# Block sums held in pairs of one accumulator bank, and transposed rows in two banks by turns

## The chip, the cores and the metric

The kernel runs on one core of one Trainium2 chip. The metric is the device time of one execution in microseconds (us), the lower the better. The profiler took one execution of the kernel; the times of other executions are given beside it.

## The reference

Sixteen samples `x` of 128 tokens by 128 features pass four layers; in all of them an index of the sample picks the weights. What matters here is the second layer, a mixture of experts, and the fourth, which takes its sum:

```python
# layer 1 of 0..3: norm over features, norm over tokens, scale and shift by sample, then
probs = softmax(h_flat @ router_w)
gates, idx = top_k(probs, 2);  gates = gates / gates.sum(-1)
hid  = relu(einsum('nd,edf->nef', h_flat, exp_w1) + exp_b1)      # 8 experts, 128 -> 512
eout = einsum('nef,efd->ned', hid, exp_w2) + exp_b2              # 512 -> 128
x = x + einsum('ned,ne->nd', eout, combine)                      # combine holds the two gates
# layer 2 rotates pairs of features by angles of the sample
# layer 3: down to 32, gelu, the sample's expert matrix, up to 128, residual, norm
```

## The kernel before, in words

Only the two experts that a token picked are computed. The 16 samples are two halves of eight. In each half the 2 x 1024 token rows are sorted by expert into 23 blocks of 128 slots, so that a block has one expert; there are `NBLK` = 46 blocks, and `BL` = 23 of them in a half.

A block n goes through five steps. POOL gathers its 128 rows from DRAM into `got` (`gather`). PE transposes two blocks at a time into the bank `got_bank` (`rows_T`), and ACT copies the pair into `gotT` (`transposed`, L707). PE multiplies by the expert's `exp_w1` (`blk_up`), ACT adds the bias and takes relu into `hid` (`hidden`, L718). PE multiplies by `exp_w2` into the bank `y_bank(n)` (`blk_down`), and DVE adds the expert's `exp_b2` on the way to `y_blk` (`add_b2`, L1409). SP stores `y_blk` to DRAM (`store_y`), and POOL later fetches each token's two rows back (`fetch_row`, L518). All matrix products are in float32; a line of the profile that says L790 is the helper `mm`, through which all of PE's products pass.

The order of work is written out by hand for each engine: a loop over k runs on PE, ACT, DVE and SP, and every engine keeps to its own order. In step k PE does `blk_up(k)`, `blk_down(k-2)`, and for odd k the transposes of blocks k+3 and k+4. DVE does `add_b2(k-1)`, loads the expert's number of the next block into a register (`b2_of`, L1545: a load, an address operation and a bounds check), and then a piece of other work that the table of `if s == ...` puts there, s being k+1. Among these pieces are:

- k = 2 to 4: statistics (`row_stats`) and factors (`film_factors`) of the samples of the second half; POOL raises to a power between the two (`power`, L492); ACT then applies the factors (`film_h`, in its steps k = 5 and 6), and PE computes the routing logits of both groups in step k = 7 (`route`).
- k = 6 to 14: the sorting of the second half (`top2`, `count_blocks`, `sort_slots`, `hot_blocks`, `hot_slots` in two parts, `block_experts`, `sources`). PE multiplies the result of `hot_slots` in steps 13 and 14 (`inverse`), and `sources` releases the second half's gathers on POOL.
- k = 36 and 37: `combine(0, ...)`, which adds the gated rows of the first four samples; PE waits for them in step 39 (`l3_T(0)`).
- k = 41 to 46: `stats3(0)` and `centred3(0)`, `combine(1, ...)`, and `scaled3(0)`, all of the fourth layer.

The waits that the change touches: `blk_down(n)` waits until block n-2 has been added (`v_y`), since the two banks 3 and 4 are used by turns; `add_b2(n)` waits for block n's product (`p_y`) and, from block 8 on, for the store that last read its place in `y_blk`; `rows_T` waits until ACT has copied the pair before out of bank 0 (`a_gT`). After the loop POOL waits for all stores (`stored(1)`) and fetches the rows of the last eight samples one by one.

Of the kernel before, what the change touches and what calls it, by code (L numbers as in the profile page):

```python
# [13 lines left out]
P = 128  # L14
# [14 lines left out]
def conditional_layers_kernel(nc, x, ids3, l0_wi, l0_wo, l0_rows, small_in, exp_w1, exp_w2, exp_b2,  # L29
                              l3_w, l3_rows, out, small_sizes, subjects):  # L30
    NB, S, D = x.shape
# [8 lines left out]
    NG = NB // GS  # L40
# [7 lines left out]
    NBLK = HALVES * BL  # L48
    MT = E3 + 2
    W0_SLOTS = 6  # L50
    RING, YRING, TRING, WRING, HRING = 16, 8, 4, 8, 3
# [15 lines left out]
    with ExitStack() as ctx:  # L67
# [9 lines left out]
        ident = sb("ident", [P, P])  # L77
# [217 lines left out]
        a_hrow = sem("a_hrow")  # L295
# [65 lines left out]
        rank_in = lambda h: (logit_bank, inv_bank)[h][:, P:P + RANK]  # L361
        rank_all = lambda h: (logit_bank, inv_bank)[h][:, P + RANK:P + 2 * RANK]
        hid_bank = lambda n: (bank[1], bank[2], bank[6])[n % 3]
        y_bank = lambda n: bank[3 + n % 2][:, 0:D]
        got_bank = bank[0][:, 0:2 * P]
        m3_bank = (bank[0], bank[1], bank[2], bank[7])
        pro = bank[7]
        q_se, q_h1, q_h2, q_s1, q_ga, q_be, q_bo = (pro[:, NB * i:NB * (i + 1)] for i in range(7))
# [231 lines left out]
        def _(act):  # L600
# [101 lines left out]
            def transposed(first, past):  # L702
                act.wait_ge(p_gT, turned(first))
                if first >= TRING:
                    act.wait_ge(p_u, first - TRING + 2)
                i, n = first % TRING, past - first
                a_.activation(gotT[:, i:i + n, :], got_bank[:, (first % 2) * P:(first % 2 + n) * P]  # L707
                              .rearrange("p (i s) -> p i s", i=n), ACT.Copy).then_inc(a_gT, 1)

            def block_expert(n):  # L710
# [75 lines left out]
        def _(pe):  # L786
# [166 lines left out]
            keep_warm(4, bank[6], ident[:])  # L953

            def rows_T(first, past):
                if first >= 1:
                    pe.wait_ge(a_gT, turned(first) - 1)
                for n in range(first, past):
                    pe.wait_ge(gat[n % RING], 16 * (n // RING + 1))
                    last = t_.transpose(got_bank[:, (n % 2) * P:(n % 2 + 1) * P], got[:, n % RING, :], ident[:])  # L960
                last.then_inc(p_gT, 1)

            def blk_up(n):
# [8 lines left out]

            def blk_down(n, e):
                pe.wait_ge(a_hid, n + 1)
                if n >= 2:
                    pe.wait_ge(v_y, n - 1)
                for c in range(FC):
                    last = mm(y_bank(n), hid[:, n % HRING, c, :],
                              w2[:, bass.ds(e, 1), c, :].rearrange("p o d -> p (o d)"),
                              start=(c == 0), stop=(c == FC - 1))  # L980
                last.then_inc(p_y, 1)
# [53 lines left out]
            for k in range(NBLK + BEHIND):  # L1035
                if k == BEHIND:
                    pe.wait_ge(v_l0, NG)
                    pe.wait_ge(l_w2, 16 * E1)
                if k == BL + BEHIND:
                    pe.wait_ge(v_exp, 2)  # L1040
                if k >= BEHIND:
                    e = pe.value_load(exp_i[0:1, k - BEHIND:k - BEHIND + 1], min_val=0, max_val=E1 - 1)
                if k < NBLK:
                    blk_up(k)
                if k == 0:
                    rows_T(1, 2)
                if k >= BEHIND:
                    blk_down(k - BEHIND, e)
                for m in pairs_at(k):
                    rows_T(2 * m, 2 * m + 2)  # L1050
                if k == 2:
                    z_transposes(2)
                if k == 3:
                    z_transposes(3)
                if k == 7:
                    route(2)
                    route(3)
                    rows_back(2)
                if k == 9:
                    rank(1)  # L1060
                    rows_back(3)
                if k == 13:
                    inverse(1, 0, KT // 2)
                if k == 14:
                    inverse(1, KT // 2, KT)
                if k == 39:
                    pe.wait_ge(a_m3, NG + 1)
                    pe.wait_ge(a_hrow, NG)
                    pe.wait_ge(l_m3, 16)
                    pe.wait_ge(v_rot, 1)  # L1070
                    pe.wait_ge(v_midx, 1)
                    l3_T(0)
                if k == 40:
                    l3_down(0)
                    l3_residual(0)
                if k == 41:
                    l3_up(0)
# [28 lines left out]
        def _(dve):  # L1106
# [296 lines left out]
                last.then_inc(v_diag, 1)  # L1403

            def add_b2(n, e):
                dve.wait_ge(p_y, n + 1)
                if n >= YRING:
                    dve.wait_ge(st_y[n % YRING], 16 * (n // YRING))
                v_.tensor_tensor(y_blk[:, n % YRING, :], y_bank(n),  # L1409
                                 b2_tab[:, bass.ds(e, 1), :].rearrange("p o d -> p (o d)"), ALU.add)\  # L1410
                    .then_inc(v_y, 1)
# [132 lines left out]
            def b2_of(n):  # L1544
                return dve.value_load(exp_i[0:1, n:n + 1], min_val=0, max_val=E1 - 1)  # L1545

            e = b2_of(0)
            for k in range(NBLK + 1):
                if k >= 1:
                    add_b2(k - 1, e)  # L1550
                    if k == BL:
                        dve.wait_ge(v_exp, 2)
                    if k < NBLK:
                        e = b2_of(k)
                s = k + 1
                if s == 3:
                    row_stats(2)
# [129 lines left out]
```

## Time and profile before

| | us |
|---|---|
| median of 3 runs | 201.2 |
| lowest and highest | 200.59, 201.83 |
| the profiled execution's own time | 199.0 |
| its span, from first to last instruction | 197.3 |
| PE busy in the span | 175.6 (89%) |
| ACT, DVE, POOL busy | 108.1, 107.4, 101.1 |

The span leaves out 1.7 us of the profiled execution that lie around the instructions. PE is the engine with the most work; the chain that ended last lies on PE for 57% of the span. The block loop runs from about 59 to 163 us, and the tail behind it is led by POOL's fetches.

### The profile page before, as it was taken

Reading aid. Unit: us, or ns where it says so; the run is one execution under the profiler, and the core shown is the slowest. Engines: PE = TensorE matmul, PEld = TensorE weight load, DVE = VectorE, ACT = ScalarE, POOL = GpSimd, SP = SyncE. Lnnn points to the kernel's source line nnn. Section 1 sums busy time; section 2 is a strip of 40 time slices with the busy share of each in tenths; the row PEclk is TensorE's granted clock in tenths of the full one; section 3 lists DMA queues with packets and bytes.
Section 4 is the critical chain, followed back from the end, with each engine's and each line's share of the span. In section 5 each row is a group of like instructions: output and inputs, shape, how many; then the busy total and the mean of one; then the engine's idle time right before and its main releaser. Section 6 shows DMA issues by size and latency. Waiting matters only on the chain.

```text
span 197.3 us, 5758 instructions
## 1 busy us (share of the span) xinstructions
PE 175.6 (89%) x1422; PEld 164.0 (83%) x1422; DVE 107.4 (54%) x537; ACT 108.1 (55%) x334; POOL 101.1 (51%) x116
## 2 busy tenths in 40 slices
PE   6999999899897599999998999999998996379870
PEld 5889999798785599999998999999987994368650
DVE  5312859988999347548624455444430372632374
ACT  3563688485643548778566786666764442011150
POOL 5223624421188747545557777777771011777700
PEclk9999999999957999999999999999999999756997
DMA  5999999887957964687788678679841012232221
GB/s 188 244 307 306 342 335 305 257 211 233 305 151 247 328 211 151 174 208 222 166 242 257 194 233 214 204 215 246 241 118 46 20 45 82 53 102 53 50 64 53
DMA packets 40490, 37.60 MB, mean 191 GB/s; under 512 B 4497, under 2 KB 31019, under 8 KB 40459
## 3 DMA queue, kind: packets, MB, share of 16 engines
q1 hardware_dynamic: 33435, 29.32, 50.9%
q0 software_dynamic: 2496, 5.12, 10.5%
q10 hardware_dynamic: 4528, 2.81, 4.6%
q8 instruction: 13, 0.21, 0.4%
q14 instruction: 18, 0.15, 0.3%
HBM read 32.11 MB, written 5.11 MB: 189 GB/s over the span
## 4 chain that ended last, share of the span: by engine, by line
PE 57%; POOL 12%; DVE 10%; DMA 9%; issue 8%; SPq 1%; ACT 1%; ACTq 0%; DVEq 0%; POOLq 0%
PE bank L790 53%; POOL w_place L518 5%; DMA got<-h_rows,src_i 3%; POOL rstd L492 3%; POOL got L507 3%; DMA w_place<-in_l_wi 2%; PE bank L960 2%; DVE hot_in L1330 2%; DVE x L1218 2%; POOL g_exp L536 1%; DMA w_place<-slot_rows,slot_i 1%; DVE st L1193 1%; DMA slot_rows<-y_blk 1%; DMA ids<-in_ids 1%; PE bank L859 1%
## 5 line engine op out<-in xcount | busy, mean ns | idle before, releaser
L718 ACT ACTIVATE hid<-bank,small 128x128 f32<-128x128 f32 x184 | 52.5, 369 | 30.1 <-PE bank L790 27.8
L507 POOL DMA_INDIRECT got<-h_rows,src_i x46 | 44.8, 974 | 23.6 <-PE bank L790 9.3
L790 PE MATMUL bank<-gotT,w_now 128*128 128x128 f32 x368 | 50.1, 280 | 2.7 <-ACT gotT L707 2.3
L790 PEld LDWEIGHTS bank<-gotT,w_now 128*128 128x128 f32 x368 | 45.4, 194 | 4.4 <-ACT gotT L707 3.8
L790 PE MATMUL bank<-w,hid 128*128 x368 | 48.6, 275 | 0.1
L790 PEld LDWEIGHTS bank<-w,hid 128*128 128x128 f32 x368 | 44.7, 192 | 0.3 <-issue 0.3
L518 POOL DMA_INDIRECT w_place<-slot_rows,slot_i x32 | 30.4, 949 | 20.2 <-issue 8.5
L1409 DVE TENSOR_TENSOR y_blk<-bank,b_tab 128x128 f32<-128x128 f32 x46 | 13.3, 290 | 36.8 <-PE bank L790 35.7
L659 ACT ACTIVATE act<-bank,small 128x128 f32<-128x128 f32 x64 | 18.3, 371 | 11.8 <-PE bank L790 11.8
L492 POOL TENSOR_TENSOR rstd<-veps,half_wide 128x4 f32<-128x4 f32 x12 | 12.3, 1023 | 16.4 <-DVE veps L1202 8.4
L790 PE MATMUL bank<-w_place,act 128*128 128x128 f32 x128 | 17.4, 279 | 0.3 <-ACT act L659 0.3
L790 PE MATMUL bank<-xT,w_place 128*128 128x128 f32 x128 | 17.2, 278 | 0.3 <-DMA w_place<-in_l_wi 0.3
L790 PEld LDWEIGHTS bank<-xT,w_place 128*128 128x128 f32 x128 | 15.5, 192 | 0.9 <-issue 0.9
L790 PEld LDWEIGHTS bank<-w_place,act 128*128 128x128 f32 x128 | 15.6, 192 | 0.6 <-ACT act L659 0.5
L726 ACT ACTIVATE xT<-bank 128x256 f32<-128x256 f32 (+2 forms) x7 | 2.9, 414 | 19.3 <-PE bank L790 16.3
L707 ACT ACTIVATE gotT<-bank 128x256 f32<-128x256 f32 (+1 forms) x24 | 9.3, 386 | 5.9 <-PE bank L960 5.4
L1434 DVE BATCH_NORM_STATS2 st<-bank 128x6 f32<-128x128 f32 x14 | 3.3, 287 | 15.5 <-PE bank L790 15.1
L960 PE MATMUL bank<-ident,got 128*128 128x128 f32 x46 | 9.6, 280 | 1.7 <-DMA got<-h_rows,src_i 1.7
L790 PE MATMUL bank<-by_gate,w_place 128*128 128x128 f32 x32 | 6.4, 356 | 4.0 <-DMA w_place<-slot_rows,slot_i 4.0
L486 POOL TENSOR_TENSOR xbT<-xT,bo_cols 128x512 f32<-128x512 f32 x4 | 4.2, 1061 | 10.7 <-ACT xT L612 6.6
L790 PEld LDWEIGHTS bank<-by_gate,w_place 128*128 128x128 f32 x32 | 5.6, 261 | 4.4 <-DMA w_place<-slot_rows,slot_i 4.4
L1193 DVE BATCH_NORM_STATS2 st<-bank 128x6 f32<-128x128 f32 x32 | 7.1, 283 | 3.2 <-PE bank L790 2.9
(212 smaller groups left out, 241.4 us busy)
## 6 DMA issues: line engine op xcount, KB each, us to landing
w_now<-in_exp_w SPq DMA_DIRECT2D x46, 256.0 KB
w_place<-in_l_wi SPq DMA_DIRECT2D x16, 256.0 KB, 5.5
w_place<-in_l_wo SPq DMA_DIRECT2D x16, 256.0 KB, 6.0
slot_rows<-y_blk SPq DMA_DIRECT2D x46, 64.0 KB
rows<-in_l_rows SPq DMA_DIRECT2D x16, 128.0 KB, 5.3
w<-in_exp_w SPq DMA_DIRECT2D x8, 256.0 KB, 4.9
x_sb<-in_x ACTq DMA_DIRECT2D x4, 256.0 KB, 4.8
h_rows<-h_row ACTq DMA_DIRECT2D x4, 256.0 KB, 5.1
```

Source lines behind the costliest of these rows:

```text
L486: g_.tensor_tensor(xbT[:, g % 2].rearrange("p (b s) -> p b s", b=GS), xT[:, g % 2].rearrange("p (b s) -> p b s", b=GS), over_tokens(bo_col ...
L492: g_.tensor_tensor(rstd[:, kind, g % 2, :], veps[:, kind, g % 2, :], minus_half, ALU.pow)\
L507: g_.indirect_dma_start(got[:, n % RING, :], None, h_dram[n // BL], bass.IndirectOffsetOnAxis(ap=src_i[:, n:n + 1], axis=0))\
L518: g_.indirect_dma_start(y_in[:, t // GS, k, t % GS, :], None, y_dram[h], bass.IndirectOffsetOnAxis(ap=slot_i[:, h, j:j + 1], axis=0))\
L659: last = a_.activation(act0[:, b % 2, c, :], up_bank(b)[:, c * P:(c + 1) * P], ACT.Gelu, bias=cols[:, bass.ds(e * FC + (R_BI + c), 1)])
L707: a_.activation(gotT[:, i:i + n, :], got_bank[:, (first % 2) * P:(first % 2 + n) * P] .rearrange("p (i s) -> p i s", i=n), ACT.Copy).then_ ...
L718: last = a_.activation(hid[:, n % HRING, c, :], hid_bank(n)[:, c * P:(c + 1) * P], ACT.Relu, bias=cols[:, bass.ds(e * FC + (R_B1 + c), 1)])
L790: return t_.matmul(out_, lhsT, rhs, start=start, stop=stop)
L960: last = t_.transpose(got_bank[:, (n % 2) * P:(n % 2 + 1) * P], got[:, n % RING, :], ident[:])
L1193: do(v_.bn_stats(st[:, kind, g % 2, k, :], src(k)))
L1218: do(v_.scalar_tensor_tensor(out=x1[:, GS * g + k, :], in0=z0[:, g % 2, k, :], scalar=rstd[:, 0, g % 2, k:k + 1], in1=rows0[:, GS * g + k, ...
L1409: v_.tensor_tensor(y_blk[:, n % YRING, :], y_bank(n), b2_tab[:, bass.ds(e, 1), :].rearrange("p o d -> p (o d)"), ALU.add)\
```

## The change

Blocks are paired as 0, then 1 and 2, 3 and 4, and so on to 43 and 44, then 45. The sums of a pair lie beside each other in one bank, and the pairs take banks 3 and 4 by turns. DVE waits for a pair's last product and adds both blocks one behind the other, in its odd steps k (and in the last one, for block 45); then it loads both expert numbers of the next pair. In even steps DVE does no add and waits for no product. `blk_down(n)` waits only for odd n, until block n-3 has been added. Transposed pairs from the tenth on (blocks 18 and 19) take bank 0 and bank 7 by turns; each waits for the copy of the pair that last lay in its bank, the first one in bank 7 for ACT's last copy out of that bank (`a_hrow`). Step k = 40 gets a wait for the copy of blocks 42 and 43, because bank 7 is used next by `l3_residual(0)`.

```diff
--- before.py
+++ after.py
@@ -361,8 +361,11 @@
         rank_in = lambda h: (logit_bank, inv_bank)[h][:, P:P + RANK]
         rank_all = lambda h: (logit_bank, inv_bank)[h][:, P + RANK:P + 2 * RANK]
         hid_bank = lambda n: (bank[1], bank[2], bank[6])[n % 3]
-        y_bank = lambda n: bank[3 + n % 2][:, 0:D]
-        got_bank = bank[0][:, 0:2 * P]
+        y_pair = lambda n: (n + 1) // 2
+        y_bank = lambda n: bank[3 + y_pair(n) % 2][:, (n + 1) % 2 * D:((n + 1) % 2 + 1) * D]
+        LONE_PAIRS = 9
+        got_bank = lambda m: (bank[0] if m < LONE_PAIRS or m % 2 == 0 else bank[7])[:, 0:2 * P]
+        pair_in_bank = lambda m: m - 1 if m < LONE_PAIRS else m - 2
         m3_bank = (bank[0], bank[1], bank[2], bank[7])
         pro = bank[7]
         q_se, q_h1, q_h2, q_s1, q_ga, q_be, q_bo = (pro[:, NB * i:NB * (i + 1)] for i in range(7))
@@ -704,7 +707,7 @@
                 if first >= TRING:
                     act.wait_ge(p_u, first - TRING + 2)
                 i, n = first % TRING, past - first
-                a_.activation(gotT[:, i:i + n, :], got_bank[:, (first % 2) * P:(first % 2 + n) * P]
+                a_.activation(gotT[:, i:i + n, :], got_bank(first // 2)[:, (first % 2) * P:(first % 2 + n) * P]
                               .rearrange("p (i s) -> p i s", i=n), ACT.Copy).then_inc(a_gT, 1)
 
             def block_expert(n):
@@ -953,11 +956,16 @@
             keep_warm(4, bank[6], ident[:])
 
             def rows_T(first, past):
-                if first >= 1:
-                    pe.wait_ge(a_gT, turned(first) - 1)
+                m = first // 2
+                if first == 1:
+                    pe.wait_ge(a_gT, 1)
+                elif m == LONE_PAIRS:
+                    pe.wait_ge(a_hrow, NG)
+                elif m >= 1:
+                    pe.wait_ge(a_gT, turned(2 * pair_in_bank(m)))
                 for n in range(first, past):
                     pe.wait_ge(gat[n % RING], 16 * (n // RING + 1))
-                    last = t_.transpose(got_bank[:, (n % 2) * P:(n % 2 + 1) * P], got[:, n % RING, :], ident[:])
+                    last = t_.transpose(got_bank(n // 2)[:, (n % 2) * P:(n % 2 + 1) * P], got[:, n % RING, :], ident[:])
                 last.then_inc(p_gT, 1)
 
             def blk_up(n):
@@ -972,8 +980,8 @@
 
             def blk_down(n, e):
                 pe.wait_ge(a_hid, n + 1)
-                if n >= 2:
-                    pe.wait_ge(v_y, n - 1)
+                if n % 2 == 1 and n >= 3:
+                    pe.wait_ge(v_y, n - 2)
                 for c in range(FC):
                     last = mm(y_bank(n), hid[:, n % HRING, c, :],
                               w2[:, bass.ds(e, 1), c, :].rearrange("p o d -> p (o d)"),
@@ -1071,6 +1079,7 @@
                     pe.wait_ge(v_midx, 1)
                     l3_T(0)
                 if k == 40:
+                    pe.wait_ge(a_gT, turned(NBLK - 3))
                     l3_down(0)
                     l3_residual(0)
                 if k == 41:
@@ -1403,7 +1412,6 @@
                 last.then_inc(v_diag, 1)
 
             def add_b2(n, e):
-                dve.wait_ge(p_y, n + 1)
                 if n >= YRING:
                     dve.wait_ge(st_y[n % YRING], 16 * (n // YRING))
                 v_.tensor_tensor(y_blk[:, n % YRING, :], y_bank(n),
@@ -1544,14 +1552,16 @@
             def b2_of(n):
                 return dve.value_load(exp_i[0:1, n:n + 1], min_val=0, max_val=E1 - 1)
 
-            e = b2_of(0)
+            e = [b2_of(0)]
             for k in range(NBLK + 1):
-                if k >= 1:
-                    add_b2(k - 1, e)
+                if k == 1 or k % 2 == 1 or k == NBLK:
+                    pair = [n for n in (k - 2, k - 1) if n >= 0 and y_pair(n) == y_pair(k - 1)]
+                    dve.wait_ge(p_y, pair[-1] + 1)
+                    for n, expert in zip(pair, e):
+                        add_b2(n, expert)
                     if k == BL:
                         dve.wait_ge(v_exp, 2)
-                    if k < NBLK:
-                        e = b2_of(k)
+                    e = [b2_of(n) for n in (k, k + 1) if n < NBLK and y_pair(n) == y_pair(k)]
                 s = k + 1
                 if s == 3:
                     row_stats(2)
```

## Rows read from the trace of the kernel before

**Rows 1.** Stretches: length, busy PE PEld DVE ACT POOL, granted clock, DMA share, GB/s.

```profile
69.30:92.00 22.70, 22.62 (x204) 22.56 (x205) 13.23 (x84) 16.14 (x53) 12.21 (x13) 1.00 0.67 191
...
115.00:138.00 23.00, 23.00 (x208) 23.00 (x208) 11.18 (x32) 15.91 (x57) 17.45 (x18) 1.00 0.80 224
```

**Rows 2.** The waits of PE over the whole span: total us, times, longest.

```profile
PE bank L790 <- ACT gotT L707: 2.3, 5, 0.7
...
PE bank L960 <- DMA got<-h_rows,src_i: 1.7, 3, 1.1
```

**Rows 3.** Order of time on PE: start, us, what, instructions, [idle before <-releaser].

```profile
79.58 1.85 PE L790 MATMUL bank<-small,hT 128*128 128x8 f32 x16
81.29 0.64 PE L878 MATMUL bank<-ident,hT 128*128 128x128 f32 x4
...
96.01 0.36 PE L790 MATMUL bank<-hot_blk,hot_in 128*128 128x46 bf16 x8
...
106.60 1.13 PE L790 MATMUL bank<-gotT,w_now 128*128 128x128 f32 x8 [0.50 <-ACT gotT L707]
...
144.59 0.60 PE L990 MATMUL bank<-ident,xbT 128*128 128x128 f32 x4
145.50 1.13 PE L790 MATMUL bank<-gotT,w_now 128*128 128x128 f32 x8 [0.31 <-ACT gotT L707]
...
147.45 1.06 PE L790 MATMUL bank<-xT,dw_rot 128*32 128x128 f32 x8
```

**Rows 4.** One line's instructions, L1545 on DVE's queue: ns min/median/max.

```profile
L1545 DVEq TENSOR_LOAD <-exp_i x46: 299/305/819, 66.8 to 162.0; - x46
L1545 DVEq FUSED_REGOPS  x46: 190/190/213, 67.3 to 162.3; - x46
```

**Rows 5.** One line's instructions, L1024 on PE's queue, 149 to 152 us.

```profile
L1024 PEldq TENSOR_LOAD <-m_idx x4: 294/298/309, 149.5 to 151.5; - x4
```

**Rows 6.** Order of time on DVE around 126 us.

```profile
126.39 0.48 DVE L1402 TENSOR_SCALAR by_gate<-ident,gates 128x128 f32<-128x128 f32 x2 [0.37 <-issue]
```

**Rows 7.** Order of time on DVE, 74 to 78 us.

```profile
74.09 0.29 DVE L1409 TENSOR_TENSOR y_blk<-bank,b_tab 128x128 f32<-128x128 f32 x1
74.79 0.16 DVE L1254 TENSOR_TENSOR film<-rstd,film_g 128x4 f32<-128x4 f32 x1 [0.41 <-POOL rstd L492]
...
77.98 0.16 DVE L1254 TENSOR_TENSOR film<-rstd,film_g 128x4 f32<-128x4 f32 x1 [0.51 <-POOL rstd L492]
```

**Rows 8.** Order of time on POOL around 77 us.

```profile
76.91 1.04 POOL L492 TENSOR_TENSOR rstd<-veps,half_wide 128x4 f32<-128x4 f32 x1 [0.93 <-DVE veps L1241]
```

**Rows 9.** Order of time on ACT around 79 us.

```profile
78.70 1.52 ACT L620 ACTIVATE hT<-bank,film 128x128 f32<-128x128 f32 x4
```

**Rows 10.** Order of time on DVE, 142 to 145 us.

```profile
142.98 0.28 DVE L1409 TENSOR_TENSOR y_blk<-bank,b_tab 128x128 f32<-128x128 f32 x1
143.56 0.62 DVE L1418 SCALAR_TENSOR_TENSOR z<-w_place,gates,x 128x128 f32<-128x128 f32 x2 [0.30 <-issue]
144.09 0.61 DVE L1426 SCALAR_TENSOR_TENSOR xbT<-w_place,gates,z 128x128 f32<-128x128 f32 x2
```

**Rows 11.** Order of time on DVE, 156 to 164 us.

```profile
156.27 0.89 DVE L1434 BATCH_NORM_STATS2 st<-bank 128x6 f32<-128x128 f32 x4 [0.37 <-issue]
...
158.59 0.28 DVE L1409 TENSOR_TENSOR y_blk<-bank,b_tab 128x128 f32<-128x128 f32 x1
158.78 0.60 DVE L1418 SCALAR_TENSOR_TENSOR z<-w_place,gates,x 128x128 f32<-128x128 f32 x2
...
163.16 0.29 DVE L1409 TENSOR_TENSOR y_blk<-bank,b_tab 128x128 f32<-128x128 f32 x1 [0.92 <-PE bank L790]
```

**Rows 12.** Order of time of PE's weight loads, 159 to 163 us.

```profile
161.85 0.97 PEld L790 LDWEIGHTS bank<-w,hid 128*128 128x128 f32 x8 [0.32 <-issue]
```

**Rows 13.** The chain that ended last, in order of time, from 163 us.

```profile
163.47 2.38 DMA slot_rows<-y_blk
```

**Rows 14.** Order of time on DVE around 94 us.

```profile
93.45 1.39 DVE L1330 TENSOR_SCALAR hot_in<-col_bf,in_blk 128x128 bf16<-128x128 bf16 x8
```

## The prediction

> **What bounds the kernel now.** I read the busy time by stage first, then the waits of PE, then each queue in order of time. In two long stretches of the loop, from 69.3 to 92 and from 115 to 138 us, PE has almost no idle time: it is busy for 22.62 of 22.70 us and for 23.00 of 23.00 us, at a granted clock of 1.00, the level of 2.4 GHz [rows 1]. In the list of PE's waits the largest are 2.3 us for ACT's copies of transposed rows and 1.7 us for gathered rows [rows 2]; inside the loop no row of it names DVE's adds, which are what `blk_down` waits for, nor the expert weights that SP loads, and the transposes (L960) wait for gathers alone, never for their bank. So the two things of which the change makes more room, sum banks and banks for transposed rows, are not what PE waits for. What can move the time is how DVE's order shifts around the adds, wherever PE stands close behind a result of DVE.
>
> **Part by part.**
>
> *Banks of transposed rows.* Removed is a wait that no row shows as costly, so its worth is 0. The new wait for `a_hrow` stands in step 15, after ACT's copies of steps 8 and 10, and is long met. The new wait in step 40 is for ACT's copy of blocks 42 and 43; ACT makes it before it copies `l3_T(0)`, and `l3_down(0)`, at 147.45 us [rows 3], waits for that second copy anyway. If this cover were gone, it would cost one copy on ACT at most. I take 0.
>
> *Adds in pairs.* The number of adds (46) and of number loads (46) stays. Half of the waits for a product fall away, which are no work. An odd block's add comes one step later, so its store does too, and behind that store on SP's queue stands the load of expert weights of a block seven steps ahead; PE waits for no such load in the list [rows 2], and a delay of about one step of seven leaves it hidden. POOL's fetches of the first half wait for the last store of block 22, the second of its pair, so they stay where they are. The last block stays alone.
>
> *What two loads in a row cost.* A register load on DVE's queue takes 305 ns and its address operation 190 ns, and then a bounds check follows [rows 4]. With one load, DVE's next operation begins 0.37 us after the end of the add, 0.66 us after its start, the add taking 0.29 us [rows 6, 7]. Four loads behind each other on PE's queue begin within 2.0 us, so one follows another by 0.67 us [rows 5]. A second load thus costs between 0.50 us (305 + 190 ns) and 0.67 us; I take 0.65 us, near to the row where loads really stand in line. The second add adds between 0 and its own 0.29 us to the issue; I take 0.10 us, since it is issued while the first runs. So after a pair DVE's next piece of work begins 0.75 us later than after a single add. It costs nothing where DVE then has time to spare; I looked for the places where PE stands behind it. The Trainium skill, "Runtime: NRT & Kernel Launch", section on the preamble breakdown, puts a register load at about 1.3 us, from HBM. The rows here show 0.305 us for loads from on-chip memory, so the trace differs and decides; by the page's figure each pair would cost an estimated 1 us more, and the two places below together 2 us more, some 204.7 us in all.
>
> *Place 1, steps 3 to 7.* DVE adds at 74.09, starts the factors of one group at 74.79, after POOL's power [rows 7], then computes the statistics of the next group; POOL waits for those and runs from 76.91 for 1.04 us [rows 8]; DVE's next factors start at 77.98 [rows 7]; ACT applies them from 78.70 to 80.22 [rows 9]. On PE sixteen instructions of `route` begin at 79.58 and the next work at 81.29 [rows 3]: (81.29 - 79.58) / 16 = 0.107 us each, so the ninth, the first of the second group, begins at about 80.44. ACT's result is there just 0.2 us earlier. After the change the first group's statistics move ahead, into the freed step 2, which takes away the 0.41 us wait for POOL. But the factors then stand behind the pair (1, 2) and two loads: 74.09 + 0.66 + 0.75 = 75.50 instead of 74.79, so 0.7 late, and this goes through statistics, POOL, factors and ACT unshortened. PE waits 0.7 - 0.2 = 0.5 us. Bounds: 0 and 0.75.
>
> *Place 2, steps 36 to 40.* DVE adds at 142.98, starts the second half of `combine(0)` at 143.56 and ends it at 144.70 [rows 10]. PE's four transposes of it begin at 144.59, and the next product at 145.50 after 0.31 us idle [rows 3]. The view names ACT's copy there, but the pair that step 40 needs was copied two steps before. I read it so: PE's queue stands at the fourth transpose until 144.70, and then has a register load of its own ahead of the product, 0.67 us by [rows 5], which makes 145.4. So this result of DVE is already late, and each further delay goes to PE in full. The pair (35, 36) cannot start before the product of block 36, as now, and with its second add and load the combination begins 0.75 us later. Bounds: 0 and 0.96 (0.67 + 0.29).
>
> *Place 3, the end.* PE's last product has an idle time of 0.32 us ahead of it at 161.85 [rows 12], which I take for the wait for block 43's add. By the new rule it needs block 42 alone, so it goes. But DVE is behind then: after the pair (39, 40) its statistics begin 0.75 us later than 156.27, and it works without a break from there to 161 us [rows 11]. At 158.59 and 158.78 an add and the work behind it follow with no gap: where DVE has a backlog, loads are partly hidden. Of the 0.75 us I count 0.2 as what is left at the last add, now at 163.16, behind which the last store (2.38 us to landing [rows 13]) and POOL's fetches follow one by one to the end. So the 0.32 us are not won; DVE takes PE's place. Bounds: -0.3 and +0.75.
>
> *Sum.* 0.5 + 0.75 + 0.2 = 1.45, say 1.5 us; PE has no idle time between these places to absorb it. The profiled execution takes 199.0 us, so it would take 200.5. Its time is 2.2 us under the median of the runs shown; I carry the difference over: 201.2 + 1.5 = 202.7 us. About 1% (2.0 us) is what a measurement of this kernel can tell from no change, so this counts as no change, on its slow side.
>
> **The rivals.**
>
> *Nothing gets longer, and some idle times go.* If DVE has the second load done while its queue still works, places 1 and 2 cost 0. The gapless 158.59 and 158.78 [rows 11] speak for hiding under backlog; against it speaks the 0.37 us gap behind an add that had waited for its product [rows 6], which is the case at both places. On top, `sources` no longer waits for an add, so the second half's gathers start earlier; the idle 0.50 us at 106.60 [rows 3] could go with it, though its cause is not seen. With 0.3 at the end: 201.2 - 0.8 = 200.4 us at best, about 201.0 in the middle.
>
> *Slower: the sorting of the second half comes late.* `hot_slots` ends at 93.45 + 1.39 = 94.84 [rows 14], and PE takes its second part from 96.01 [rows 3], 1.17 us later. The pair (7, 8) delays the sorting by 0.75, and the pair (9, 10) with its loads now stands between the two parts, where one add stood: up to 0.75 + 0.28 more. That is up to 1.8 us late against 1.17 + 0.5 (PE's own delay), so it just fits. One load took 0.82 us [rows 4], 0.5 more than usual; four loads lie in this stretch. It decides once DVE is more than 1.7 us late; with two to four slow loads PE waits 1 to 2 us for `inverse`. Then 202.7 + 1 to 202.7 + 2, in the middle 204.0 us.
>
> *It does not do what it says.* PE still waits for adds, since DVE adds later: `blk_down` of an odd block needs the pair that ended two blocks before, so it has some five products' time. I see no place where DVE lags so far, and price it at 0; it is part of the first rival.
>
> **How the numbers follow.** The forecast of a small loss: 0.5. Nothing gets longer: 0.28. Sorting late: 0.22. The likeliest time is 202.7 us. From the best case, 200.4, to the middle of the slow rival, with a little above it for the bounds of places 1 to 3: 204.2. Faster by over 1% would take 2 us, while the idle times of PE that I found in reach add up to 0.50 + 0.31 + 0.32 us: 0.04. Slower by over 1% (203.2): most of the slow rival and the upper end of the forecast: 0.24. Within 1%: 0.72.
>
> **What would show it.** Right: DVE's second factors about 0.7 us later against PE's products, and an idle time of some 0.5 us in `route`; about 1 us idle instead of 0.31 ahead of step 40; the last add bound by DVE and not by PE; gaps of about 1 us after a pair of adds. Wrong: `route` without a gap, or 0.4 us after pairs too (loads overlap), or idle time at `inverse`. The whole would be wrong if gathers or granted clock changed at the start of the loop, where nothing of the change acts.

## The result, and the profile after

| | before | after |
|---|---|---|
| median of 10 runs each, beside each other | 200.92 us | 204.02 us |
| ratio after to before, 95% interval | | 1.014 [1.0095, 1.018] |
| profiled execution (span) | 199.0 us (197.3) | 202.85 us (201.1) |

The ratios, here and below, compare only executions within 1.5% of the fastest of the same kernel. By the ratio the change makes the kernel slower by some 2.8 us (1.9 to 3.6). The forecast was a loss of 1.5 us. The two profiled executions are 3.85 us apart. To see where that lies I read three starts on PE and one on POOL, and only the lengths between them: A, the transposes of gathered rows ahead of `route`; B, those ahead of `l3_T(0)`; C, the transposes of `l3_T(1)`; D, POOL's first fetch behind the last store. A to B holds place 1 and the sorting, B to C places 2 and 3, C to D the last store. In before, in order of time on PE and on POOL, and then the first fetch in after:

```profile
79.36 0.38 PE L960 MATMUL bank<-ident,got 128*128 128x128 f32 x2
...
144.37 0.38 PE L960 MATMUL bank<-ident,got 128*128 128x128 f32 x2
...
163.50 0.66 PE L990 MATMUL bank<-ident,xbT 128*128 128x128 f32 x4 [0.49 <-DVE y_blk L1409]
```

```profile
166.81 1.02 POOL L518 DMA_INDIRECT w_place<-slot_rows,slot_i  x1 [8.05 <-DMA slot_rows<-y_blk]
```

```profile
170.49 1.02 POOL L521 DMA_INDIRECT w_place<-slot_rows,slot_i  x1 [6.89 <-DMA slot_rows<-y_blk]
```

| | A | A to B | B to C | C to D |
|---|---|---|---|---|
| before | 79.36 | 65.01 | 19.13 | 3.31 |
| after | 81.76 | 65.82 | 20.28 | 2.63 |

The 2.40 us ahead of A are not put down to the change: 1.43 of them are there at the first product of the loop, ahead of everything it touches, and the next section shows how much A varies from profile to profile. What is left is 0.81 + 1.15 - 0.68 = 1.28 us; under 0.2 us lie behind D and outside of the span. PE in order of time, in the changed kernel (line numbers are higher by 3 to 9):

```profile
81.76 0.38 PE L968 MATMUL bank<-ident,got 128*128 128x128 f32 x2
81.98 0.96 PE L793 MATMUL bank<-small,hT 128*128 128x8 f32 x8
83.48 1.03 PE L793 MATMUL bank<-small,hT 128*128 128x8 f32 x8 [0.55 <-ACT hT L623]
84.37 0.64 PE L881 MATMUL bank<-ident,hT 128*128 128x128 f32 x4
...
96.74 0.62 PE L793 MATMUL bank<-hot_blk,hot_in 128*128 128x46 bf16 x8
97.85 1.13 PE L793 MATMUL bank<-gotT,w_now 128*128 128x128 f32 x8 [0.49 <-ACT hid L721]
...
109.81 1.13 PE L793 MATMUL bank<-gotT,w_now 128*128 128x128 f32 x8
...
147.58 0.38 PE L968 MATMUL bank<-ident,got 128*128 128x128 f32 x2
147.80 0.38 PE L998 MATMUL bank<-ident,xbT 128*128 128x128 f32 x2
148.49 0.59 PE L998 MATMUL bank<-ident,xbT 128*128 128x128 f32 x2 [0.31 <-DVE xbT L1434]
149.54 1.13 PE L793 MATMUL bank<-gotT,w_now 128*128 128x128 f32 x8 [0.46 <-issue]
...
167.86 0.66 PE L998 MATMUL bank<-ident,xbT 128*128 128x128 f32 x4 [1.18 <-DVE y_blk L1417]
```

Against [rows 3]: the sixteen instructions of `route` were one group; now the second eight wait 0.55 us for ACT's fourth group, and from the first of them to `L881` it takes 2.39 us instead of 1.71 (place 1, +0.68). The first part of the sorted product takes 0.62 us, where both parts took 0.36, and a wait of 0.49 us follows (the sorting; from the transposes ahead of this part to the second part, +0.62). The view names ACT's `hid` for that wait, but the product behind it waits for an older block of `hid`. PE's weight loads show what it was. The fifth of the part waits for DVE's `hot_in` until 97.08 us; the register load of step 14, which begins at 97.1 us, stands behind it, and only then comes the next product:

```profile
97.08 0.17 PEld L793 LDWEIGHTS bank<-hot_blk,hot_in 128*128 128x128 bf16 x4 [0.19 <-DVE hot_in L1339]
97.82 0.52 PEld L793 LDWEIGHTS bank<-gotT,w_now 128*128 128x128 f32 x4 [0.56 <-issue]
```

The 0.50 us ahead of the 21st step is not there (-0.49). From B to step 40 it takes 1.96 instead of 1.13 us (place 2, +0.83), and the rest of B to C is 0.32 us longer (place 3).

DVE in order of time, the same kernel: three pairs of adds, the work behind them, and the end of the loop.

```profile
76.50 0.49 DVE L1417 TENSOR_TENSOR y_blk<-bank,b_tab 128x128 f32<-128x128 f32 x2 [3.76 <-PE bank L793]
77.92 0.16 DVE L1263 TENSOR_TENSOR film<-rstd,film_g 128x4 f32<-128x4 f32 x1 [0.94 <-issue]
...
91.33 0.49 DVE L1417 TENSOR_TENSOR y_blk<-bank,b_tab 128x128 f32<-128x128 f32 x2 [1.19 <-PE bank L793]
92.76 0.23 DVE L1306 SCALAR_TENSOR_TENSOR pos<-blk_start,pos 128x64 f32<-128x64 f32 x1 [0.95 <-issue]
...
94.94 2.10 DVE L1339 TENSOR_SCALAR hot_in<-col_bf,in_blk 128x128 bf16<-128x128 bf16 x8
96.85 0.47 DVE L1417 TENSOR_TENSOR y_blk<-bank,b_tab 128x128 f32<-128x128 f32 x2
97.25 1.38 DVE L1339 TENSOR_SCALAR hot_in<-col_bf,in_blk 128x128 bf16<-128x128 bf16 x8
...
159.69 0.49 DVE L1417 TENSOR_TENSOR y_blk<-bank,b_tab 128x128 f32<-128x128 f32 x2 [7.49 <-PE bank L793]
161.10 0.89 DVE L1442 BATCH_NORM_STATS2 st<-bank 128x6 f32<-128x128 f32 x4 [0.93 <-issue]
...
166.75 0.48 DVE L1417 TENSOR_TENSOR y_blk<-bank,b_tab 128x128 f32<-128x128 f32 x2
167.51 0.29 DVE L1417 TENSOR_TENSOR y_blk<-bank,b_tab 128x128 f32<-128x128 f32 x1 [0.29 <-issue]
```

Behind a pair that has waited for its product, DVE idles for 0.93 to 0.95 us with nothing to wait for, where one add left 0.37 us [rows 6]. From the start of the add to the next work: 77.92 - 76.50 = 1.42 us, against 0.66. The last add waits for issue and no longer for PE [rows 11].

### The profile page after: what moved, and what is told of

Read it like the earlier page. It is cut to its first block, busy times and chain, and to the rows that moved or that the text cites. A ratio compares the mean times of both kernels' runs of the same rounds, so it can differ in the third digit from the quotient of the medians.

```text
span 201.1 us, 5719 instructions
## 1 busy us (share of the span) xinstructions
PE 179.1 (89%) x1422; PEld 167.1 (83%) x1422; DVE 104.8 (52%) x537; ACT 108.2 (54%) x334; POOL 101.3 (50%) x116
## 4 chain that ended last, share of the span: by engine, by line
PE 37%; POOL 20%; DVE 15%; issue 12%; DMA 9%; DVEq 3%; ACT 1%; SPq 1%; ACTq 0%; POOLq 0%
PE bank L793 33%; POOL w_place L521 9%; POOL got L510 6%; POOL rstd L495 4%; DMA w_place<-slot_rows,slot_i 3%; DMA got<-h_rows,src_i 3%; DVEq L1553 3%; DMA slot_rows<-y_blk 3%; DVE st L1202 2%; DVE hot_in L1339 2%; DVE x L1227 2%; POOL g_exp L539 1%; DVE z L1426 1%; PE bank L968 1%; PE bank L804 1%
## 5 line engine op out<-in xcount | busy, mean ns | idle before, releaser
L793 PE MATMUL bank<-gotT,w_now 128*128 128x128 f32 x368 | 51.1, 283 | 2.6 <-ACT gotT L710 1.3
L793 PEld LDWEIGHTS bank<-gotT,w_now 128*128 128x128 f32 x368 | 46.2, 197 | 4.7 <-ACT gotT L710 3.0
L1417 DVE TENSOR_TENSOR y_blk<-bank,b_tab 128x128 f32<-128x128 f32 x46 | 11.3, 285 | 34.8 <-PE bank L793 32.1
L793 PE MATMUL bank<-xT,w_place 128*128 128x128 f32 x128 | 18.0, 286 | 0.0
L793 PEld LDWEIGHTS bank<-xT,w_place 128*128 128x128 f32 x128 | 16.4, 201 | 0.2 <-issue 0.2
L793 PE MATMUL bank<-ident 128*128 128x128 f32 x30 | 7.7, 437 | 1.9 <-POOL half_wide L470 1.9
```

The lines of the kernel that those rows point to most:

```text
L793: return t_.matmul(out_, lhsT, rhs, start=start, stop=stop)
L1417: v_.tensor_tensor(y_blk[:, n % YRING, :], y_bank(n), b2_tab[:, bass.ds(e, 1), :].rearrange("p o d -> p (o d)"), ALU.add)\
```

## The experiments

The theory on test: the second of two register loads in a row keeps DVE's queue empty for 0.6 us at each pair, and PE stands behind DVE at the places above. Rivals: the two banks with their new waits cost the time; or the pairs as such, which stand ahead of other work and wait for the later of two sums. All profiles by the same marks, each kernel with its ratio to the kernel before:

| kernel | A | A to B | B to C | C to D | ratio, 95% interval |
|---|---|---|---|---|---|
| before_again | 81.08 | 64.98 | 19.11 | 3.32 | 0.999 [0.994, 1.004] |
| after_again | 81.73 | 66.23 | 22.54 | 2.62 | 1.014 [1.005, 1.023] |
| pairs_one_bank | 81.42 | 67.39 | 20.31 | 2.62 | 1.011 [1.002, 1.020] |
| two_banks_only | 80.13 | 64.26 | 20.36 | 3.34 | 0.997 [0.991, 1.003] |
| before_two_loads | 79.08 | 67.47 | 23.10 | 2.44 | 1.043 [1.032, 1.055] |
| split_loads | 81.73 | 65.04 | 19.02 | 2.44 | 0.993 [0.988, 0.999] |
| sorting_first | 83.66 | 64.87 | 20.17 | 2.63 | 1.003 [0.998, 1.008] |
| combine_first | 79.31 | 65.68 | 19.12 | 2.62 | 1.014 [1.007, 1.022] |
| work_first | 80.03 | 65.03 | 18.23 | 2.44 | 0.989 [0.980, 0.998] |
| work_first_split | 80.81 | 64.76 | 18.52 | 2.44 | 0.990 [0.980, 0.999] |
| work_first_again | 80.77 | 64.53 | 18.48 | 2.44 | 0.990 [0.983, 0.997] |
| before_work_first | 82.41 | 65.59 | 19.43 | 2.43 | 1.002 [0.997, 1.007] |

A lies between 79.1 and 83.7 us, and the slowest kernel of all has the earliest A. The five profiles without pairs have it at 80.4 us on average, the nine with pairs at 81.2 us. With this spread that is no difference that can be told, so nothing ahead of A is put down to the change; a loss of some tenths there is not ruled out.

**The same kernels again.** No edit.

> The kernel before once more, for the bound of the measurement and for a second profile of its early part. Both theories: ratio 1.00 within 0.5%. If the start of the first pair of up-projections (59.8 us in the profile of before, 61.3 us in that of after) differs by 1 us between two profiles of this one kernel, then that 1.4 us of the difference between the profiles of before and after is no work of the change.

> The changed kernel once more: ratio 1.014 as measured, between 1.009 and 1.019. The losses that belong to the change must return in this second profile at the same places (the route's second group behind the fourth FiLM factor, the product that stands before the sorting of the second half, the transpose of the first combined unit, the end of the adds); those that do not return are chance.

The bound of the measurement holds (0.999). The loop's first product began at 59.83 and 59.39 us in the two profiles of before, at 61.26 and 61.43 us in those of after, so these two pairs did not settle the start; later profiles did: 59.16 us in work_first and 60.99 us in work_first_again, which are one kernel. In the second profile of after the waits in `route` and behind the sorted product are back to the hundredth (0.55 and 0.49 us), and so is PE's wait for the last add (1.18 us). The wait ahead of the 21st step, gone in the first profile, is there again (0.46 us), so its absence was chance. And place 2 is larger there: from B to step 40 it takes 2.76 us, 0.80 more than in the first profile. Most of that is not DVE's order. The first half of the combine waited 1.79 us for its fetched rows and began 1.55 us ahead of B, against 2.28 us in the first profile. Something more follows. PE in order of time, then stretches (length, busy PE, PEld, DVE, ACT, POOL, granted clock, DMA share, GB/s):

```profile
148.18 0.38 PE L998 MATMUL bank<-ident,xbT 128*128 128x128 f32 x2
149.67 0.59 PE L998 MATMUL bank<-ident,xbT 128*128 128x128 f32 x2 [1.11 <-DVE xbT L1434]
150.72 1.70 PE L793 MATMUL bank<-gotT,w_now 128*128 128x128 f32 x8 [0.46 <-issue]
152.22 1.91 PE L793 MATMUL bank<-w,hid 128*128 x8
```

```profile
140.00:149.00 9.00, 8.56 (x77) 8.32 (x76) 3.75 (x15) 6.34 (x23) 6.70 (x8) 1.00 0.83 238
...
150.70:155.20 4.50, 4.48 (x24) 4.06 (x24) 0.49 (x2) 1.34 (x5) 0.95 (x1) 0.62 0.10 27
155.20:160.00 4.80, 4.28 (x36) 3.89 (x34) 0.00 (x0) 2.10 (x6) 0.95 (x1) 1.00 0.15 41
```

Behind PE's wait of 1.11 us the granted clock of a stretch is 0.62, a mixture of the two levels; eight products take 1.91 us instead of 1.06. B to C is 2.26 us longer than in the first profile: 0.80 us by place 2, and 1.46 us behind step 40, with the lower clock.

**One part of the change each.**

```diff
 pairs_one_bank = before, with
-        y_bank = lambda n: bank[3 + n % 2][:, 0:D]
+        y_pair = lambda n: (n + 1) // 2
+        y_bank = lambda n: bank[3 + y_pair(n) % 2][:, (n + 1) % 2 * D:((n + 1) % 2 + 1) * D]
 ... and the waits of blk_down and add_b2 and DVE's loop over k as in after
 two_banks_only = before, with the definitions and waits of the two banks
```

> The sums in pairs alone; transposed rows stay in one bank. Theory of the vector engine (adds and register loads in pairs make its next work late): all of the loss stays, ratio 1.012 to 1.016, with the same gaps of 0.9 us behind the pairs of adds; at most the 0.5 us wait at the 21st step is back, which makes it no faster than the whole change. Rival theory of the banks (the two banks of transposed rows, with their other waits, cost the time): ratio 1.00 to 1.005.

> The two banks of transposed rows alone; sums as before, one add and one register load at each step. Theory of the vector engine: no loss, ratio 0.997 to 1.003 (at best the 0.5 us wait at the 21st step is gone). Rival theory of the banks: ratio 1.01 or more.

The loss goes with the pairs (1.011, just under the expected 1.012 to 1.016) and not with the banks (0.997). The rival of the banks falls. In pairs_one_bank the wait in `route` is there, and this time the clock drops behind it, 1.6 us longer from A to B than in after:

```profile
83.16 1.03 PE L791 MATMUL bank<-small,hT 128*128 128x8 f32 x8 [0.56 <-ACT hT L621]
...
84.51 1.21 PE L791 MATMUL bank<-gotT,w_now 128*128 128x128 f32 x8
85.52 1.91 PE L791 MATMUL bank<-w,hid 128*128 x8
```

two_banks_only shows what 0.75 us won from A to B are worth. PE came to `l3_T(0)` earlier and waited there:

```profile
145.75 0.59 PE L997 MATMUL bank<-ident,xbT 128*128 128x128 f32 x2 [0.76 <-DVE xbT L1434]
```

The combine waited 2.12 us for fetched rows. POOL issues gathers and fetches without a gap, one each 1.25 us, from the first gather of the second half on; from there to the first combine it took 141.93 - 100.22 = 41.71 us in before, 42.29 us here, 41.38 us in after and 42.50 us in after_again. A PE that is faster in between only waits longer at `l3_T(0)`. POOL in order of time, two_banks_only:

```profile
101.03 0.95 POOL L509 DMA_INDIRECT got<-h_rows,src_i  x1 [1.65 <-DVE src_i L1358]
102.28 0.95 POOL L509 DMA_INDIRECT got<-h_rows,src_i  x1 [0.30 <-issue]
```

**Load by load.** First the second load taken out of its row; then a useless second load put into the kernel before.

```diff
 split_loads = after, with
-                    e = [b2_of(n) for n in (k, k + 1) if n < NBLK and y_pair(n) == y_pair(k)]
+                    e = [b2_of(k)] if k < NBLK else []
+                elif k >= 2:
+                    e.append(b2_of(k))
 before_two_loads = before, with
                         e = b2_of(k)
+                        b2_of(k)
```

> The changed kernel with its two register loads taken apart: one behind each pair of adds, the other at the head of the next step, where the vector engine's sequencer has nothing to do. Theory of the two loads in a row: the gap behind a pair of adds falls from 0.93 us to 0.3 to 0.5 us, and half or more of the loss is won back: ratio to the kernel before 1.003 to 1.009 (the changed kernel: 1.014). Rival theory of the order (the adds of a pair stand ahead of the step's other work and wait for the later of two sums): the gap falls, but the time stays at 1.011 to 1.016.

> The kernel before with one more register load behind each add, whose value nobody uses; sums, banks, waits and order as before. Theory of the two loads: the gap behind an add goes from 0.3 to 0.4 us to some 0.9 us wherever other work follows, FiLM factors and sorting come later, the tensor engine waits in the route and ahead of the sorted product as in the changed kernel, ratio 1.006 to 1.015. Rival theory (the loads are hidden beside the engine's queue, the loss comes from paired sums or from banks): 0.997 to 1.003.

Pairs, banks, number and order of the adds unchanged, and the whole loss is gone: 0.993, below the expected 1.003 to 1.009. DVE's order of time at the same pair as above, and PE's at `route`:

```profile
90.67 0.49 DVE L1417 TENSOR_TENSOR y_blk<-bank,b_tab 128x128 f32<-128x128 f32 x2 [1.18 <-PE bank L793]
91.49 0.22 DVE L1306 SCALAR_TENSOR_TENSOR pos<-blk_start,pos 128x64 f32<-128x64 f32 x1 [0.33 <-issue]
```

```profile
81.95 1.91 PE L793 MATMUL bank<-small,hT 128*128 128x8 f32 x16
```

The gap is 0.33 us instead of 0.95 us, so the second load cost 0.62 us at this pair, which had waited for its product; `route` is one group again. A to B and B to C are those of the kernel before (65.04 and 19.02 us). The Trainium skill, "DMA: Bandwidth & Descriptors", section "Latency and other measured facts", gives a `tensor_load` a floor of about 600 ns. As the time of the instruction alone the trace does not agree (305 ns [rows 4]); the 0.62 us is what the load costs together with its address operation, its check and the gaps between them.

The useless load costs 4.3%, far over the 0.6 to 1.5% expected; it stands in every step. PE then waits for DVE's adds themselves. The profile is the fastest of its six executions, 205.1 us against a median of 209.9 us, so it shows only a part of the loss: A to B is 2.46 us longer than in before and B to C 3.97 us. Order of time on PE, and the stretch behind, at a granted clock near the lower level (the tail of before has a shorter one, 0.50 from 170.6 to 180.7 us):

```profile
81.20 1.03 PE L790 MATMUL bank<-small,hT 128*128 128x8 f32 x8 [0.94 <-ACT hT L620]
...
166.78 1.15 PE L790 MATMUL bank<-w,hid 128*128 x8 [0.95 <-DVE y_blk L1409]
169.65 0.58 PE L990 MATMUL bank<-ident,xbT 128*128 128x128 f32 x2 [1.72 <-DVE y_blk L1409]
```

```profile
169.60:185.00 15.40, 14.11 (x58) 11.61 (x59) 6.25 (x32) 2.12 (x4) 9.86 (x11) 0.51 0.27 75
```

**Place by place.** In both, the step's other work stands ahead of the pair's adds and loads in some odd steps.

```diff
 after, with the pieces of work of a step in pieces(s), and
+                ahead = k % 2 == 1 and k <= 13        # sorting_first
+                ahead = k == 37                       # combine_first
+                if ahead:
+                    pieces(k + 1)
                 if k == 1 or k % 2 == 1 or k == NBLK:
...
+                if not ahead:
+                    pieces(k + 1)
```

> The changed kernel with the other work of the odd steps up to the 13th ahead of the pair's adds and loads (place 1 and the sorting of the second half alone). Theory of the vector engine's order: the waits of 0.55 us in the route and 0.49 us behind the sorted product are gone; from the transposes ahead of the route to those ahead of the first combined unit 64.4 to 65.2 us (changed kernel 65.8 us, kernel before 65.0 us); the indices of the second half come 1.3 us earlier against the route, and with them the Pool engine's unbroken row of fetches. Ratio 1.003 to 1.010. Rival (what is won there is given back where the first combined unit waits): the wait there grows by as much, 1.010 to 1.015.

> The changed kernel with one step altered: at the 38th step the second half of the first combine stands ahead of the pair's adds and loads (place 2 alone). Theory of the vector engine's order: the wait of the transpose of the first combined unit (0.31 us in one profile of the changed kernel, 1.11 us in the other) is gone; from the transposes of gathered rows ahead of that unit to the transposes of the next unit the tensor engine takes 19.2 to 19.7 us (changed kernel 20.3 us, kernel before 19.1 us); the waits of 0.55 us in the route and 0.49 us behind the sorted product stay. Ratio 1.006 to 1.012. Rival (the combine is late by its fetched rows alone, which the Pool engine issues one behind the other): the wait stays, 1.011 to 1.016.

sorting_first: both waits are gone (`route` is one group of 1.85 us), A to B is 64.87 us, and nothing is given back later (B to C 20.17 us; the wait at `l3_T(0)` is 0.29 us). The ratio falls to 1.003, so place 1 and the sorting carry most of the loss. combine_first: `l3_T(0)` is one group without a wait and B to C is 19.12 us, 1.16 us shorter and just under the expected 19.2 to 19.7 us. Its ratio does not show it: 1.014, over the expected 1.006 to 1.012, with an interval 1.5% wide. That profile was the fastest of its six runs, 199.1 us against a median of 203.2 us. So place 2 is shown in the trace alone.

**All odd steps, with and without the loads apart, and the order alone.**

```diff
 work_first = after, with
+                if k % 2 == 1:
+                    pieces(k + 1)
                 if k == 1 or k % 2 == 1 or k == NBLK:
...
+                if k % 2 == 0:
+                    pieces(k + 1)
 work_first_split = work_first and split_loads; before_work_first = before, pieces ahead in every step
```

> The changed kernel with the other work of the odd steps (FiLM factors, sorting, the second half of the first combine, statistics) ahead of the pair's adds and loads; both loads still in a row. Theory of the two loads: what is late in the changed kernel stands behind the loads in odd steps, so it comes as early as before or earlier, the waits of 0.55 us, 0.49 us and 0.3 to 1.1 us on the tensor engine are gone, ratio 0.996 to 1.004; the gap of 0.9 us stays but delays only work of even steps. Rival theory (the paired sums and their waits cost by themselves, wherever the other work stands): 1.008 to 1.015.

> Both edits together. Theory of the two loads in a row and the order: at least as fast as the better of the two, ratio 0.993 to 1.003; if the wait at the 21st step (0.5 us) is won and is not given back at the first combined unit, it is faster than the kernel before by 0.2 to 0.5%. Rival theory (paired sums cost by themselves): 1.008 to 1.015.

> The changed kernel with the other work of all odd steps ahead of adds and loads, once more, beside the three others. Both theories: 0.985 to 0.994, and faster than either part of that order alone; the first fetch of the last rows 2.5 us behind the last add, as in its first profile (3.4 us in the kernel before).

> The kernel before with the other work of every step ahead of its add and its load; banks, sums and waits as before. It tells how much of the 1% by which the changed kernel with that order is faster than the kernel before belongs to the order alone. Theory (the kernel before waits for the vector engine at few places, 0.5 us at the end of the loop at most, so the order alone gives little; the rest comes from the pairs, whose last store has landed some 0.8 us sooner): 0.994 to 1.001. Rival (the order alone gives it): 0.986 to 0.992.

With the work ahead, even two loads in a row cost nothing: 0.989 and again 0.990, better than the expected 0.996 to 1.004, a gain of some 1% over the kernel before, and 2.4% over the change. The loads apart add nothing to that. The rival of the pairs as such falls. The order alone gives nothing (1.002, just over the expected 0.994 to 1.001): there the adds of the kernel before come late, and PE waits for one:

```profile
87.97 1.15 PE L790 MATMUL bank<-w,hid 128*128 x8 [0.33 <-DVE y_blk L1409]
```

So the change has a worth, once DVE's order uses it: B to C is 18.2 to 18.5 us, 0.6 to 0.9 us under the kernel before, with the last add bound by PE again. That it is the pairs' room in the sum banks is argued; no run has this order with the pairs and a single bank of transposed rows.

## Why the prediction was right, and where its size was off

**The mechanism** was right, and close at its core. Forecast: DVE's next work 0.75 us later behind a pair, 0.65 for the second load and 0.10 for the second add. Measured: 1.42 - 0.66 = 0.76 us, of which 0.62 us is the load; that the sum is right to the hundredth is luck, as the two small misses cancel. The factors forecast for 75.50 us came at 77.92 us, with A 2.40 us later: 75.52.

**The size** was not. The forecast gave 0.72 to a time within 1% of the kernel before and 0.24 to one slower than that; the measured 1.4%, 0.95% to 1.8%, is nearly all in the second. The 204.0 us lie just under the upper end of the range, 204.2 us, which was there for a slow sorting with a cause that the runs do not show.

**The sum's own terms** were each a little small: place 1 0.5, measured 0.68; place 2 0.75, measured 0.83; place 3 0.2, measured 0.32 (0.17 in combine_first). Together 1.83 instead of 1.45 us. In place 2 the 0.83 comes about in another way than forecast: the pair is added with no wait behind the first half of the combine, the gap behind it is 0.72 and not 0.93 us, and the fetched rows come 0.16 us later against B; in after_again, with later rows, the place costs 1.63 us, over its bound of 0.96. So the fetched rows are a part of its price that the forecast left out. In place 3 the last add is bound by DVE and its loads, as forecast.

**The term at 0 that was mis-sized** is the sorting of the second half, which the forecast held to fit just so and gave to a rival of 22%. It costs 0.62 us, under the rival's price of 1 to 2 us, and at another place. The forecast weighed the second part of `hot_in`, where PE came 1.17 us later. That room held: in after this part begins 0.72 us late (97.25 against 93.45 + 3.08 = 96.53 us, 3.08 us being what PE has lost by then, 2.40 + 0.68) and ends at 98.63 us, 1.08 us before PE takes it at 99.71. The step that failed is that the first part was not looked at. It had no room: in before PE's next product begins 0.82 us behind its end, and in after 97.85 - (94.94 + 2.10) = 0.81 us, with PE's own register load in between. In before, on DVE and on PE:

```profile
88.90 0.23 DVE L1297 SCALAR_TENSOR_TENSOR pos<-blk_start,pos 128x64 f32<-128x64 f32 x1 [0.38 <-issue]
...
91.94 1.39 DVE L1330 TENSOR_SCALAR hot_in<-col_bf,in_blk 128x128 bf16<-128x128 bf16 x8 [0.52 <-issue]
```

```profile
94.15 1.13 PE L790 MATMUL bank<-gotT,w_now 128*128 128x128 f32 x8
```

The first part is late for another reason than slow loads. The sorting starts 0.78 us late behind the pair (92.76 against 88.90 + 3.08 us). It catches up where an add and its load used to stand between `hot_tmp` and `hot_in`: 94.94 us, against 91.94 + 3.08 = 95.02. But then the eight instructions of `hot_in` take 2.10 us instead of 1.39, since one of them now runs beside POOL's product of 0.80 us; in before that product ran from 91.31 to 92.11 us, mostly beside the add and the 0.52 us gap. In split_loads the slow instruction is there too, but `hot_in` begins earlier, 12.13 us behind A against 12.58 us in before.

**What no term had.** The last store's way to the first fetch is 0.68 us shorter. It is short in all profiles but the three in which DVE's order is that of the kernel before and no load is added, so it is no property of the pairs; why is open. The stretches of lower clock were in no term either. Five profiles are of kernels in which pairs and two loads stand ahead of other work; two of them have a drop of the granted clock within some 2 us of one of the new waits, at a cost of 1.6 us (pairs_one_bank, against after) and 1.5 us (after_again), a small sample. In the nine others it is 1.00 from 83 to 163 us, though two_banks_only and before_two_loads have waits of 0.76 and 0.94 us there. That the clock fell because of the wait is argued from its place.

**What stays open.** The profile of after shows 0.68 + 0.83 + 0.32 + 0.62 - 0.49 - 0.68 = 1.28 us, and 1.77 without the -0.49, which is chance. The measured loss is 1.9 to 3.6 us. The rest, about 1 us, no profile places. The two drops of the clock cannot stand in for it, since those two executions (204.1 and 206.8 us) are not among those that the ratios compare; place 2 with later rows could, and so could a part ahead of A that the spread hides.

**Banks at 0** held (0.997). The 0.50 us at the 21st step come and go with either number of banks, and would be given back at `l3_T(0)` at least in part. **Pairs at 0** held between A and C, where split_loads is within 0.1 us of the kernel before; of the 0.95 us that it is shorter from A to D, 0.87 are the last store's way. With the better order they win 1%, and some 0.4% of that is the last store's way too. **The first rival** (loads hidden) fell at the pairs that had waited for their product, and held where DVE has a backlog: behind the pair at 96.85 us no gap follows. Its time, 200.4 to 201.0 us, is near to what the loads apart reach (a median of 199.7 us). **The 1.3 us for a load** of the Trainium skill, "Runtime: NRT & Kernel Launch", section on the preamble breakdown, which are for the loads from HBM at launch, were no guide; the rows' 0.50 to 0.67 us were.

## What to carry to other kernels

An instruction that an engine's own queue must finish before it can issue the next costs in full where the queue has just run empty, as here right behind a wait (0.62 us), and less or nothing under a backlog; put what others need ahead of such a wait, and spread the loads over steps in which the queue still has work. When steps are merged in pairs, cost what is merged along with them, and look for room at the first part of a result that is handed over in parts. A wait of half a microsecond on a saturated TensorE may cost more than itself: in two profiles here the clock fell behind one, though the runs do not show that the wait was the cause. Read the granted clock behind each new wait, in more than one profile.

## What the runs showed of the hardware

**DVE beside POOL.** Of the 16 instructions of `hot_in` in the second half's sorting the median takes 242 ns and one 851 ns, the one that begins with POOL's product of 0.80 us (95.10 us). In split_loads it is one of 824 ns; in before, where `hot_in` begins only 0.17 us before the product ends, the longest takes 479 ns. After, before, and the product in after:

```profile
L1339 DVE TENSOR_SCALAR hot_in<-col_bf,in_blk x16: 235/242/851, 94.9 to 98.4; 128x128 bf16<-128x128 bf16 x16
```

```profile
L1330 DVE TENSOR_SCALAR hot_in<-col_bf,in_blk x16: 246/250/479, 91.9 to 94.6; 128x128 bf16<-128x128 bf16 x16
```

```profile
95.10 0.80 POOL L502 TENSOR_TENSOR hot_blk<-hot_tmp,col_bf 128x368 bf16<-128x368 bf16 x1 [1.89 <-DVE hot_tmp L1332]
```

The Trainium skill, "SBUF — State Buffer", section "SBUF: two separate sides", has DVE in its faster modes and GpSimd take one shared port pair in turns, each for a whole instruction; the 851 ns agree, though no run shows in which mode `hot_in` ran. Kernels that shift DVE against POOL can meet this at a new place.

**TensorE early in the span.** From 7 to 11 us PE did 28 matmuls in the profile of before and 19 in that of after, at a granted clock of 1.00 in both, with the same program up to there. Five of the twelve later profiles have it too, of kernels with and without the change. With it the loop's first product begins at 61.0 to 61.4 us, without it at 58.7 to 59.8 us. So it accounts for the 1.43 us above, and work_first and work_first_again, one kernel without and with it, show it to be chance; what brings it on is open.

```profile
7.00:11.00 4.00, 3.67 (x28) 3.13 (x28) 0.57 (x3) 2.57 (x6) 1.04 (x1) 1.00 0.97 278
```

```profile
7.00:11.00 4.00, 4.00 (x19) 3.74 (x19) 0.60 (x4) 1.73 (x3) 1.04 (x1) 1.00 1.04 282
```
